# A 16-head attention that makes the following layer norm itself

### Which function is being tuned?

```python
xn = _layernorm(x)
x = x + tanh(g_xattn[layer]) * attention(xn, ctx)     # softmax(q k^T / sqrt(8) + bias or mask) v, Wo in layers 1 and 3
xn = _layernorm(x)                                    # (x - mean) / sqrt(var + 1e-5)
x = x + tanh(g_ffn[layer]) * ffn(xn)
```

### What was edited?

After each update of a batch the attention centres the new `xT` (a matmul with `center` into a bank of `SP`), keeps it in `xn`, squares it, averages it (a matmul with `mean`), takes Ln and Exp, and multiplies. For batches 0, 1 and 2 this is done within steps 8, 9 and 11 (8, 9 and 10 where there is no output projection), for batch 3 behind the last update. The three norm phases between a 16-head attention and its feed-forward are gone. The weights of the ternary MLP, of the router and bias of layer 1, and of layer 3 are loaded during the attention; the expert loads of slots 8 to 15 in layer 1 start with the router. The norms ahead of the attentions are as they were.

```diff
--- before.py
+++ after.py
@@ -204,6 +204,8 @@
...
                    first=False, later_loads=None):
+
...
@@ -309,6 +311,12 @@
...
             sem(n) for n in ("den_log", "den_ready", "o_normed", "y_ready", "x_updated"))
+        centred, c_kept, squared, var_ready, var_log, rstd_ready, normed = (
+            sem(n) for n in ("centred", "c_kept", "squared", "var_ready", "var_log", "rstd_ready", "normed"))
+        if relbias:
+            nsq, nln, nrs = (biasQ[:, n, 0:S] for n in range(3))
+        else:
+            nsq, nln, nrs = (sb(n, [P, S])[:, :] for n in ("nsq", "nln", "nrs"))
 
         def tokens(b):
...
@@ -327,7 +335,14 @@
...
 
-        slots = [item for t in range(-1, STEPS) for item in group(t)] + ([("out", B - 1)] if wo else [])
+        def early(t):
+            return group(t)[:2] + ([("centre", norm_at[t])] if t in norm_at else [])
+
+        def late(t):
+            return group(t)[2:] + ([("spread", norm_at[t])] if t in norm_at else [])
+
+        slots = group(-1) + [item for t in range(STEPS) for item in early(t) + late(t)]
+        slots += ([("out", B - 1)] if wo else []) + [("centre", B - 1), ("spread", B - 1)]
         slot_of = {item: n for n, item in enumerate(slots)}
 
...
@@ -390,8 +409,23 @@
...
 
+                def centre(b):
+                    bank = slot_free(("centre", b))
+                    pe.wait_ge(x_updated, b + 1)
+                    nc.tensor.matmul(SP[:, bank, :], c.center[:, :], c.xT[:, tokens(b)], start=True,
+                                     stop=True).then_inc(centred, 1)
+
+                def spread(b):
+                    bank = slot_free(("spread", b))
+                    pe.wait_ge(squared, b + 1)
+                    nc.tensor.matmul(SP[:, bank, :], c.mean[:, :], nsq, start=True, stop=True).then_inc(var_ready, 1)
+
...
@@ -512,18 +546,20 @@
...
                     scores(t)
-                    fill(group(t - 1)[2:] if t else lead[-2:])
+                    fill(late(t - 1) if t else lead[-2:])
                     if t:
                         values(t - 1)
                     elif rope:
                         pe.wait_ge(q_log, B)
-                    fill(group(t)[:2])
-                fill(group(STEPS - 1)[2:])
+                    fill(early(t))
                 if bias and wo:
                     pe.wait_ge(b_sum, 1)
                 values(STEPS - 1)
+                fill(late(STEPS - 1))
                 if wo:
                     out(B - 1)
+                centre(B - 1)
+                spread(B - 1)
...
@@ -591,6 +627,28 @@
...
+                def square(b):
+                    if b:
+                        act.wait_ge(var_ready, b)
+                    if b < B - 1:
+                        act.wait_ge(c_kept, b + 1)
+                        src = c.xn[:, tokens(b)]
+                    else:
+                        act.wait_ge(centred, b + 1)
+                        src = SP[:, slot_of[("centre", b)] % 2, :]
+                    if relbias and b == 0:
+                        act.wait_ge(tableq_made, 3 * B)
+                    nc.scalar.activation(nsq, src, ACT.Square).then_inc(squared, 1)
+
+                def root(b):
+                    act.wait_ge(var_ready, b + 1)
+                    nc.scalar.activation(nln, SP[:, slot_of[("spread", b)] % 2, :], ACT.Ln, bias=LN_EPS)\
+                        .then_inc(var_log, 1)
+                    act.wait_ge(var_log, b + 1)
+                    if b:
+                        act.wait_ge(normed, b)
+                    nc.scalar.activation(nrs, nln, ACT.Exp, scale=-0.5).then_inc(rstd_ready, 1)
+
...
@@ -600,7 +658,15 @@
                     if i == 0 and b:
                         denominator(b - 1)
                     exponentials(t, 1)
+                    if t - 1 in norm_at:
+                        root(norm_at[t - 1])
+                    if t in norm_at:
+                        square(norm_at[t])
+                if STEPS - 1 in norm_at:
+                    root(norm_at[STEPS - 1])
                 denominator(B - 1)
+                square(B - 1)
+                root(B - 1)
 
...
@@ -690,6 +756,19 @@
...
+
+                def keep_centred(b):
+                    dve.wait_ge(centred, b + 1)
+                    nc.vector.tensor_copy(c.xn[:, tokens(b)], SP[:, slot_of[("centre", b)] % 2, :]).then_inc(c_kept, 1)
+
+                def scale_state(b):
+                    dve.wait_ge(rstd_ready, b + 1)
+                    if b < B - 1:
+                        dve.wait_ge(c_kept, b + 1)
+                        src = c.xn[:, tokens(b)]
+                    else:
+                        src = SP[:, slot_of[("centre", b)] % 2, :]
+                    nc.vector.tensor_tensor(c.xn[:, tokens(b)], src, nrs, ALU.mult).then_inc(normed, 1)
 
...
@@ -810,9 +889,16 @@
...
+                    if t - 1 in norm_at:
+                        scale_state(norm_at[t - 1])
+                    if t in norm_at:
+                        keep_centred(norm_at[t])
+                if STEPS - 1 in norm_at:
+                    scale_state(norm_at[STEPS - 1])
                 normalise(B - 1)
                 update(B - 1)
-                dve.wait_ge(x_updated, B)
+                scale_state(B - 1)
+                dve.wait_ge(normed, B)
...
@@ -849,7 +935,21 @@
...
+class TernaryWeights:
+
+
+    def __init__(self, c, ctx, name):
+        self.dram = c.dram
+        self.Wf, self.Wp = (ctx.enter_context(c.nc.sbuf_tensor(f"{name}_{n}", [P, 4 * P], F32)) for n in ("Wf", "Wp"))
+        self.ln = ctx.enter_context(c.nc.sbuf_tensor(f"{name}_ln", [P, 8], F32))
+        self.loaded = c.sem(f"{name}_loaded")
+
+    def load(self, sp):
+        for dst, src in ((self.Wf, "F0_W1"), (self.Wp, "F0_W2"), (self.ln, "F0_ln")):
+            sp.dma_start(dst[:, :], self.dram[src]).then_inc(self.loaded, 16)
+
+
+def ternary_ffn(c, name, gate, weights):
...
@@ -1169,7 +1261,7 @@
...
 
-def route(c, ctx, router, softmax=True):
...
@@ -1190,6 +1282,11 @@
...
         with nc.Block() as block:
+            if loads:
+                @block.sync
+                def _(sp):
+                    loads(sp)
+
             @block.tensor
...
@@ -1667,15 +1764,32 @@
...
+class SharedWeights:
+
+
+    def __init__(self, c, ctx, name):
+        self.dram = c.dram
+        self.router = Router(c, ctx, name + "r", 16, "F3_router")
+        self.Wg, self.Wu, self.Wd = (ctx.enter_context(c.nc.sbuf_tensor(f"{name}_{n}", [P, 10, P], F32))
+                                     for n in ("Wg", "Wu", "Wd"))
+        self.wsg = ctx.enter_context(c.nc.sbuf_tensor(f"{name}_wsg", [P, P], F32))
+        self.pair = ctx.enter_context(c.nc.sbuf_tensor(f"{name}_pair", [P, 8, P], F32))
+        self.loaded = c.sem(f"{name}_loaded")
+
+    def load(self, sp):
+        self.router.load(sp)
+        for dst, src in ((self.Wg[:, :, :], "F3_Wg"), (self.Wu[:, :, :], "F3_Wu"), (self.Wd[:, :, :], "F3_Wd"),
+                         (self.wsg[:, :], "F3_Wsg"), (self.pair[:, :, :], "pair")):
+            sp.dma_start(dst, self.dram[src]).then_inc(self.loaded, 16)
+
+
...
@@ -2329,18 +2434,12 @@
...
         ring.extend(c, ctx)
-        router = Router(c, ctx, name + "r", E, "F1_router", bias="F1_router_b")
-        b1 = ctx.enter_context(nc.sbuf_tensor(name + "_b1", [P, PAIRS * 8], F32))
-        b_loaded = c.sem(name + "_b_loaded")
 
         def start_loads(sp):
-            router.load(sp)
-            sp.dma_start(b1[:, :], d["F1_b1"]).then_inc(b_loaded, 16)
             for i in range(ring.EARLY, R):
                 ring.load(sp, i, i)
 
-        norm_x(c, name + "_n", start_loads)
-        top, place = route(c, ctx, router, softmax=False)
+        top, place = route(c, ctx, router, softmax=False, loads=start_loads)
 
         def sb(n, shape, dt=F32):
...
@@ -2687,15 +2786,33 @@
             ring = ExpertRing(c, until_moe)
             c.disp = nc.dram_tensor("dispatched", [4096 + 3 * T, D], F32, kind="Internal").ap()
             c.rows_zeroed = c.sem("rows_zeroed")
-            head_attention(c, "a0", 0, "L0_Wq", "L0_Wk", "L0_Wv", bias=True, mask=True, first=True,
-                           later_loads=lambda sp: first_expert_loads(c, ring, sp))
-            ternary_ffn(c, "f0", 4)
-            head_attention(c, "a1", 1, "L1_Wq", "L1_Wk", "L1_Wv", wo="L1_Wo", bias=True, relbias=True)
-            capacity_moe(c, "f1", 5, ring)
+            with ExitStack() as until_ternary:
+                ternary = TernaryWeights(c, until_ternary, "f0")
+
+                def during_a0(sp):
+                    ternary.load(sp)
+                    first_expert_loads(c, ring, sp)
+
+                head_attention(c, "a0", 0, "L0_Wq", "L0_Wk", "L0_Wv", bias=True, mask=True, first=True,
+                               later_loads=during_a0)
+                ternary_ffn(c, "f0", 4, ternary)
+            router = Router(c, until_moe, "f1r", 64, "F1_router", bias="F1_router_b")
```

(52 more changed lines are left out.)

### Where does the old version spend its time?

How to read it: one execution, slowest core, us unless ns; L and a number is a source line. 1 busy time by engine, 2 the same in 40 slices (tenths; PEclk the granted TensorE clock), 3 DMA queues, 4 the chain that set the end, 5 groups by cost and what they waited for, 6 DMA issues and landing times. The chain is left out here.

```text
span 1665.8 us, 20177 instructions
## 1 busy us (share of the span) xinstructions
PE 1376.4 (83%) x6819; PEld 601.6 (36%) x6819; DVE 810.4 (49%) x1565; ACT 747.2 (45%) x1447; POOL 510.1 (31%) x464
## 2 busy tenths in 40 slices
PE   6878687559946999999999999998568847867997
PEld 2224322325522333333343333332336622233433
DVE  4857675532333555545555554553432327414443
ACT  4455434524424566655555665664323433442111
POOL 0100360035400445545554544455056511000000
PEclk9999898569966999999999999999779968988999
DMA  8300400639340000000000000000311130010000
GB/s 262 148 13 1 117 1 2 233 96 346 107 135 7 1 1 1 1 1 1 1 0 1 1 1 0 1 1 0 135 33 45 39 91 0 1 63 0 0 0 25
DMA packets 41622, 79.70 MB, mean 48 GB/s; under 512 B 7347, under 2 KB 27699, under 8 KB 40495
## 3 DMA queue, kind: packets, MB, share of 16 engines
q1 hardware_dynamic: 36982, 69.15, 12.4%
q0 software_dynamic: 4544, 9.32, 2.0%
HBM read 70.64 MB, written 10.94 MB: 49 GB/s over the span
## 5 line engine op out<-in xcount | busy, mean ns | idle before, releaser
L2175 DVE TENSOR_REDUCE a_nmp<-a_SP 128x2 bf16<-128x590 f32 (+1 forms) x256 | 197.2, 770 | 267.3 <-PE a_SP L1944 265.4
L2103 ACT ACTIVATE a_prob<-a_TP 128x512 f32<-128x512 f32 x256 | 138.9, 594 | 154.7 <-PE a_TP L1932 153.7
L1962 PE MATMUL a_O<-a_prob,a_V 128*64 128x512 f32 (+1 forms) x640 | 172.2, 617 | 1.5 <-DVE a_on L2213 1.5
L1929 PE MATMUL a_TP<-a_qn,a_kn 64*128 64x512 f32 (+1 forms) x640 | 166.3, 597 | 1.0 <-DVE a_negm L2238 0.5
L2260 POOL TENSOR_TENSOR a_acc<-a_acc,a_prob 128x512 f32<-128x512 f32 x128 | 158.8, 1274 | 2.3 <-DVE a_acc L2226 1.6
L2250 POOL TENSOR_TENSOR a_acc<-a_prob 128x512 f32<-128x512 f32 x64 | 79.9, 1268 | 204.9 <-ACT a_prob L2103 204.9
L667 DVE TENSOR_REDUCE a_nm<-a_SP 128x6 bf16<-128x462 f32 x144 | 78.6, 581 | 41.7 <-PE a_SP L367 24.4
L1944 PEld LDWEIGHTS a_SP<-a_knb,a_qnb 64*128 64x128 bf16 x512 | 24.8, 93 | 163.3 <-issue 86.7
L1944 PE MATMUL a_SP<-a_knb,a_qnb 64*128 64x295 bf16 (+1 forms) x512 | 76.5, 295 | 3.2 <-DVE a_nmp L2175 2.6
L829 POOL TENSOR_TENSOR a_biasQk<-a_biasQ,a_negQ 128x1232 bf16<-128x1232 f32 x12 | 32.4, 2710 | 147.2 <-DVE a_negQ L725 128.7
L1773 ACT ACTIVATE f_sl<-f_GP 128x512 f32<-128x512 f32 x40 | 23.9, 597 | 113.3 <-PE f_BP L1760 97.5
(11 more groups left out here) (428 smaller groups left out, 2832.8 us busy)
## 6 DMA issues: line engine op xcount, KB each, us to landing
ring_w<-in_F_w SPq DMA_DIRECT2D x64, 512.0 KB
f_yg<-dispatched SPq DMA_DIRECT2D x20, 256.0 KB, 4.4
a_maskT<-in_maskT SPq DMA_DIRECT2D x4, 576.0 KB
a_biasT<-in_biasT SPq DMA_DIRECT2D x1, 2304.0 KB
f_b<-in_F_b SPq DMA_DIRECT2D x1, 1664.0 KB, 7.2
f_W<-in_F_w SPq DMA_DIRECT2D x1, 1536.0 KB, 11.6
f_W<-in_F_w SPq DMA_DIRECT2D x1, 1408.0 KB, 6.3
f_V<-in_F_v SPq DMA_DIRECT2D x1, 1408.0 KB, 9.2
```

Of the source, the lines that this page charges most:

```text
L1929: nc.tensor.matmul(TP[0:hi - lo, h, :], kn[HALF[h], g % 4, lo:hi], qn[HALF[h], g % 4, :], start=True, stop=False)
L1962: mm = nc.tensor.matmul(O[HALF[h], :], V[0:n, g % 4, kc, HALF[h]], prob[0:n, kc, h, :], start=kc == 0, stop=kc == NC - 1)
L2103: nc.scalar.activation(prob[0:n, kc, h, :], TP[0:n, h, :], ACT.Exp, bias=rowneg[0:n, g // NP:g // NP + 1] if kc == 0 else 0.0)\
L2175: nc.vector.tensor_reduce(nmp[:, u // 2, u % 2, :], SP[:, :, 0:hi - lo], AX.X, ALU.max, negate=True).then_inc(s_used, 1)
```

### How fast was the old version?

| | |
|---|---|
| median of 3 runs | 1672.04 us (1670.81 to 1679.15) |
| the profiled execution | 1667.56 us, its span 1665.8 us |
| mean granted TensorE clock | 0.909 of full speed |
| TensorE matmuls, busy | 1376.4 us (83%) |
| VectorE, busy | 810.4 us (49%) |
| ScalarE, busy | 747.2 us (45%) |
| GpSimd, busy | 510.1 us (31%) |

### What was predicted before the run?

No engine was taken as full where the change acts: each norm stands behind a barrier, engines waiting in turn. -20 + 17 + 5.5 + 2 = +4.5 us on 1672.04 gave 1676.5, lowered to 1675 us, range 1662 to 1687.

### Faster or slower?

Run time went up by 0.83%.

The changed kernel takes 1687.12 us (median of 10 runs, 1682.58 to 1693.83) against 1672.61 us before (10 runs): 0.83% slower, ratio 1.0083, 95% interval 1.0065 to 1.0101. The profiled executions are 19.5 us apart (span 1685.3 against 1665.8 us), because the profiled execution of the kernel before, 1667.56 us, lies 5 us under its median; that of the changed kernel is its median.

The account below looks back on a forecast made before the run.

Parts of the forecast that it names:

- four terms: Norm phases saved -20 us, attention steps +17, expert loads with the router +5.5, last router's clock +2; in all +4.5 us.
- within half a per cent: Whole kernel: time within 0.5% of the kernel before, chance 0.58.
- the case to which it gave a chance of 0.22: Whole kernel: slower by over 0.5%, chance 0.22.
- The price of the steps: Attention steps: norms of batches 0 to 2 cost 5.5 us on each attention, +17 us.
- The third norm ahead of the last denominator: Attentions with output projection: third norm's Ln and Exp precede the last denominator and wait for a matmul, 2.5 us.
- What the removed phases give back: Norms behind attentions: only batch 3 stays exposed, 7 to 8 us with waits; 6 to 7 saved three times, -20 us.
- The loads beside the router: Layer 1: 16 expert loads start with the router, so the small table behind them lands later, +5.5 us.
- The last router at the lower clock: Last router: after a thinner stretch of matmuls its 5.4 us run partly at the lower clock, +2 us.
- The rival: Attention steps: TensorE's idle time swallows the extra work, at 2 us each attention; kernel about 1661 us, no separate chance given.

### Why the kernel became slower, and where the prediction fell short

The prediction summed four terms to +4.5 us, forecast 1675 us in a range of 1662 to 1687, with "within half a per cent" as the likeliest case, and the kernel came out at 1687.12 us, 14.5 us above the 1672.61 before. That is the very edge of the range, and the case to which it gave a chance of 0.22. The four effects that it named all acted, but the price of the steps was mis-sized by 7 us and the saving by 3, both to the same side. It had also taken 1.5 us off its sum, as the step costs were "rather too high than too low"; they were too low. (The terms are read from two profiled executions that lie 19.5 us apart.)

**Main cause.** Norming batches 0 to 2 inside the attention steps costs more (24.2 us) than it takes out of the exposed norm phases (16.8 us). From the second to the last update the three attentions take 35.1, 34.8 and 30.7 us instead of 27.8, 25.6 and 23.1: +24.2 us. With all four norms put behind the last update instead, and the rest of the change kept, these stretches were 27.8, 23.6 and 23.2 us and the kernel took 1674.5 us. (The second is 2.0 us shorter than before through its granted clock, 1.00 against 0.86.)

**The price of the steps (forecast +17, measured +24.2).** The prediction took 5.5 us for each attention: 6 us of added matmuls in steps where TensorE idles 0.7 to 2.3 us, and one wait, that of the third norm where there is an output projection. This is the step that fell short. On balance nothing fell into idle time: busy time +21.1 us, of which 18 are the added matmuls (nine norms at 2.0 us), and idle time +3.1. And the second norm waits as well: TensorE stood 3.29, 3.38 and 1.96 us ahead of its mean matmul in the three attentions. The one without an output projection, where the named wait does not occur, still paid 7.3 us. What a step does to its queues is seen in layer 0, step 10. First the kernel before:

```profile
98.50 1.12 PE L417 MATMUL a_TP<-a_qT,a_kx 32*103 32x512 f32 x8 [0.58 <-DVE a_added L709]
...
100.55 1.07 PE L435 MATMUL a_O<-a_prob,a_V 103*32 103x512 f32 x8 [0.72 <-ACT a_prob L536]
101.43 1.04 PE L440 MATMUL a_DEN<-a_prob,rowmask 103*32 103x512 f32 x8
103.38 1.12 PE L417 MATMUL a_TP<-a_qT,a_kx 32*102 32x512 f32 x8 [0.91 <-DVE a_added L709]
```

Then the changed kernel:

```profile
98.36 1.12 PE L451 MATMUL a_TP<-a_qT,a_kx 32*103 32x512 f32 x8
...
99.55 0.58 ACT L645 ACTIVATE a_nln<-a_SP 128x512 f32<-128x512 f32 x1
...
100.82 0.69 DVE L771 TENSOR_TENSOR xn<-xn,a_nrs 128x512 f32<-128x512 f32 x1 [0.61 <-ACT a_nrs L650]
101.43 0.68 DVE L762 COPY xn<-a_SP 128x512 f32<-128x512 f32 x1
102.03 2.35 DVE L788 TENSOR_TENSOR a_added<-a_TP,a_maskT 103x1024 f32<-103x1024 f32 x2
102.21 0.63 ACT L641 ACTIVATE a_nsq<-xn 128x512 f32<-128x512 f32 x1 [1.42 <-DVE xn L762]
102.99 1.10 PE L421 MATMUL a_SP<-a_nsq,mean 128*128 128x512 f32 x2 [3.29 <-ACT a_nsq L641]
104.01 1.93 PE L469 MATMUL a_O<-a_prob,a_V 103*32 103x512 f32 x8
...
105.72 1.88 PE L474 MATMUL a_DEN<-a_prob,rowmask 103*32 103x512 f32 x8
...
108.58 1.12 PE L451 MATMUL a_TP<-a_qT,a_kx 32*102 32x512 f32 x8
```

The scores are made from 98.36 us, and the exponentials of the step before, which the values need, are done at 99.65. But the mean matmul of batch 1 stands ahead of them in TensorE's queue. It waits for the square, the square for VectorE's copy, the copy for VectorE's scaling of batch 0, and that for ScalarE's Ln and Exp. TensorE stands 3.29 us. From 98.36 to 102.99 its granted clock was 1.00, and from 102.99 to 107.6, behind that idle time, 0.63 on average of full speed, mostly the lower of its two levels (1.2 and 2.4 GHz): the value and denominator matmuls take 1.93 and 1.88 us instead of 1.07 and 1.04. The addition for the next exponentials also starts only at 102.03, behind copy and scaling. The next scores begin at 108.58, 10.2 us after these; before, the same two starts were 4.9 us apart. The Trainium skill, in "PSUM — Partial Sum Buffer", section "Engine vs sequencer instructions", says that matmuls start and complete in program order; the trace agrees, as the ready value matmuls stayed behind the waiting one for 3.29 us.

Two runs split this cost. With the same work in another order (copy before scaling, square before Ln and Exp, last denominator ahead of the third norm) the steps took 93.4 us in all instead of 100.6, and the kernel 1678.4 us: 7.2 of the 24.2 us were order, and probably more, as the second attention's last 7 us ran in the reordered kernel at a granted clock of 0.50. With the norm matmuls of batches 0 to 2 made twice, TensorE was busy 16.5 us longer and the steps grew by 12.8: nearly full price in layer 3 (5.9 of 6.1 us), 3.7 and 3.2 us in layers 0 and 1, where the copies partly ran in the waits. Why layer 3 differs is not shown; the share of the window in which TensorE was busy was 73 to 74% in all three before the copies. On the reordered kernel the same copies cost 3.4 us in layers 0 and 3. And in the reordered kernel without copies TensorE's busy time in the steps was 20.3 us above the kernel before and its idle time 3.4 us below, so with that order some of the work did fall into idle time. How the 17 us that the reordered kernel still pays divide between TensorE's own time and the remaining waits is not settled.

**The third norm ahead of the last denominator (forecast 2.5 us on the path).** Right: in layer 3 the denominator's Ln began 3.30 us after the start of the last denominator matmuls, and 1.11 us with the order turned, 2.2 us less.

**What the removed phases give back (forecast -20, measured -16.8).** The prediction took 7 to 8 us for the exposed norm of batch 3, the tail from the last update to the feed-forward. It takes 8.4 us three times, since each engine waits for the one before, and the two fp32 matmuls take 2.05 us each at a granted clock of 0.50, where they took 1.02 at the full clock. With filler matmuls in the waits they took 1.10 us, the tails 7.2, 6.8 and 6.8 us, and the kernel 1679.5 us: 7.6 of the 14.5 us came back, by these tails, by the last router, and by a higher clock in the steps of layer 1 (0.95 against 0.89). A norm phase of four batches hides such waits in one another: with all four behind the last update the tails took only 12.6, 12.6 and 13.6 us, 4.2 to 5.2 us more than for one batch. So taking three of four batches out of the tail wins 4 to 5 us for each attention, and each attention paid 7 to 9 us in its steps for it.

**The loads beside the router (forecast +5.5, measured +6.1).** Right: the stretch from the router's end to the experts in layer 1 took 45.0 us instead of 38.9. The small tables that VectorE needs after the router are issued behind 8.4 MB of expert weights. They were read 24.3 us after the issue of those weights in the changed kernel, and again 24.3 us after it where filler matmuls made the router 3.3 us shorter; that gain came back as a longer wait (9.52 us instead of 6.12). The Trainium skill, in "DMA: Bandwidth & Descriptors", section "Queues, rings and completion order", says that on each DMA engine descriptors are consumed in ring order; these two equal delays agree. With the weights issued behind the tables and the token stores, that stretch fell to 38.8 us, but the experts, with their weights coming later, took up to 3.3 us longer, and the kernel won only 2.8 us (1684.3 us).

**The last router at the lower clock (forecast +2).** The router took 7.0 us instead of 5.45, so +1.5, and 4.54 us with the filler matmuls. The rest of layer 3, from the router's end on, was another 3.5 us longer in this trace, 172.4 instead of 168.9 us; in the six experiments it took 171.1 to 172.5 us, also with the filler matmuls. In its longest part 304 matmuls took 135.9 us instead of 132.6, at a mean granted clock of 0.96 instead of 0.98. Why the clock was lower is not settled, and a share may lie with the profiled execution of before, which was 5 us under its median.

**The rival.** The strongest way to the other side was that the steps swallow the work in TensorE's idle time, at 2 us each. They took 7.3, 9.2 and 7.7 us. In the step shown above TensorE's idle time was the wait in a loop of scores, addition and exponentials, and the norm lengthened that loop as well.

### What carries over to other kernels?

Idle time of an engine in a stage is free room only for work whose inputs are there when its turn comes: work that itself runs through three in-order queues (matmul, copy, square, matmul, Ln, Exp, multiply) delays what stands behind it in each, so price it by the time from one loop start to the next and not by busy shares. Before batches are pulled out of a pipelined phase, ask what one batch alone costs there: here four cost 12.6 us and one 8.4, so three of them were worth 4 us, not three quarters of the phase. And issue small loads that are needed soon ahead of the bulk, or the shorter phase ahead of them turns into a wait.

### What did the runs show of the hardware that was not expected?

- An idle time of 3.29 us of TensorE within an attention step was followed by 4.6 us at a mean granted clock of 0.63, where the same step of the kernel before stood at 1.00. With the other order the idle time in that place was 2.38 us, and the granted clock of the whole window from the second to the last update of layer 0 was 1.00.
- In the tails of layers 1 and 3, with 0.84 to 0.94 us idle ahead of each matmul and more idle time before the last update, the granted clock was 0.50; matmuls whose output nobody reads brought the tail's matmuls to 1.10 us and the first router from 7.06 to 3.76 us.
- A small table was read 24.3 us after the issue of 8.4 MB ahead of it in two kernels whose routers took 7.06 and 3.76 us, and 3.5 us after its own issue in the kernel that issued them behind it: when it comes is set by what is in the queue ahead of it.
